# Attentional factorization machine on eight Trainium2 cores: the first group as two streams of 64 samples, and Gram matrices in four quarters of the array

## The chip, the cores and the metric

One Trainium2 chip. The same program runs on all 8 cores, each on its own 512 of the 4096 samples. The metric is the device time of the slowest core in microseconds. Engines are named as in the profile: PE is TensorE (PEld its weight loads), DVE VectorE, ACT ScalarE, POOL GpSimd, SP SyncE.

## What is computed

```python
linear_part = jnp.sum(lin_table[x], axis=1)                  # x: 4096 x 40 indices
embd = V_table[x]                                            # 4096 x 40 x 64
pw = embd[:, :, None, :] * embd[:, None, :, :]               # all pairs of fields
h = jax.nn.relu(jnp.einsum('bijk,ka->bija', pw, W1) + b1)    # W1: 64 x 64
scores = jnp.einsum('bija,ao->bijo', h, W2) + b2
probs = jax.nn.softmax(scores, axis=2)
weighted_embd = jnp.sum(jnp.sum(probs * pw, axis=2), axis=1)
return jax.nn.sigmoid(linear_part + weighted_embd @ Wf + bf)[:, 0]
```

Everything is float32. Pairs (i, j) and (j, i) have the same score, so 820 pairs per sample are enough. The sum of probs * pw against Wf needs, for each sample, the 40 x 40 matrix of dot products of its fields weighted by Wf: its Gram matrix.

## The kernel before

**Layout.** A core's 512 samples are 2 groups (g) of 2 halves (h) of 128. Tile `et` holds a group's embeddings turned: partition 64h + k, column 128 f + sample for field f. A pair of fields is one block of 128 columns for both halves, and 8 pairs (1024 columns) make a unit: 205 units in all, the first 102.5 of group 0.

**Gathers.** POOL issues one indirect DMA (L342) for each field and half of a group, 80 a group. Each fetches a row of 65 numbers for each of 128 samples, one sample a partition, into `raw`. Two are in flight: POOL waits for the landing of the last but one. Between gathers it runs a memset (L340) as filler, or, in group 1 at the gathers listed in `SQUARES_AT`, the two copies of a `square_run` (L312, L313), which place one row of finished scores in the 40 x 40 table `square`. Every 8 gathers complete a block of 4 fields. PE turns it with 4 transposes (`turn`, L368), ACT copies it to `et` (L444).

**A unit.** DVE multiplies fields (L556) into the ring `prod` of 6 units; rows run f = 0, 1, 2, ... with pairs (0..f, f), so that f + 1 pairs come with each new field. In group 0 the field that is multiplied with is read from PSUM, in group 1 from `et`. PE multiplies by W1 (`hidden`, L398), 4 matmuls of 64 rows and 64 columns of the array for each unit, one in each quarter; ACT applies bias and ReLU (L528). PE then multiplies by W2 (`scores`, L411), for two units together every second unit, into rows of a PSUM bank, which is read out when a block of units (`BLOCKS`) is complete: stage copy (L490), transposes (L372), copy to `seq` (L460).

**Gram matrices.** 11 parts a group. For a part ACT scales 12 samples' columns of `et` by Wf (`scale`, L482). PE then runs, for each of these samples and each half, one matmul of 64 rows by 40 columns that streams 40 columns (L386): half 0 in the upper left quarter of the array, half 1 in the lower right one. ACT copies the PSUM bank to `gram` (L472). Then 10 uses "gram" turn it (L377, copy to `dot` L465). Parts and these uses alternate between PSUM banks 6 and 7, as the field blocks do.

**Order.** PE and ACT work strictly in a written order: before unit u PE does what `FIELDS_AT`, `PARTS_AT`, `GRAM_AT` and `turn_of_batch` put at u. A turn of a field block waits at its place for its landing, and everything behind it waits too. ACT does scale (one unit ahead), then empties what PE filled at u, then exponentials, then ReLU of unit u. DVE does the products with softmax steps between them at units listed in `PARTS` (the steps of group 0 begin at unit 160 and wait for the squares). After the last product it adds up the linear part (L632) and finishes.

## Time and profile before

| | us |
|---|---|
| median of 3 runs | 441.98 (441.39 to 442.72) |
| the profiled execution | 440.16 |
| span of its slowest core (core 3) | 437.6 |
| shortest span of a core (core 6) | 432.1 |
| busy in the span: PE / DVE / ACT / POOL | 377.4 / 291.3 / 282.7 / 243.4 |
| PE share of the chain that ended last | 79% |

The profile is of core 3. The profiled execution's time is 2.6 us over its span. Busy shares are means over the whole run; the run has a start (to about 55 us) in which PE has gaps, a long middle, a stretch with Gram parts, and an end of about 20 us without matmuls of units.

### The profile page before, as it was taken

Reading aid. Unit: us, or ns where it says so; the run is one execution under the profiler, and the core shown is the slowest. Engines: PE = TensorE matmul, PEld = TensorE weight load, DVE = VectorE, ACT = ScalarE, POOL = GpSimd, SP = SyncE. Lnnn points to the kernel's source line nnn. Section 1 sums busy time; section 2 is a strip of 40 time slices with the busy share of each in tenths; the row PEclk is TensorE's granted clock in tenths of the full one; section 3 lists DMA queues with packets and bytes.
Section 4 is the critical chain, followed back from the end, with each engine's and each line's share of the span. In section 5 each row is a group of like instructions: output and inputs, shape, how many; then the busy total and the mean of one; then the engine's idle time right before and its main releaser. Section 6 shows DMA issues by size and latency. Waiting matters only on the chain.

```text
span 437.6 us, 10670 instructions; the slowest of 8 cores (432.1 to 437.6 us)
## 1 busy us (share of the span) xinstructions
PE 377.4 (86%) x3681; PEld 129.0 (29%) x3681; DVE 291.3 (67%) x353; ACT 282.7 (65%) x329; POOL 243.4 (56%) x447
## 2 busy tenths in 40 slices
PE   0223599999999999999999999999999999999930
PEld 0010122222212222222222222666535674332210
DVE  0231575698777777877888877433859964539975
ACT  1012356767777876778777877766688766678641
POOL 5777767777667777876789877782015000030310
PEclk9997889999999999999999999999999999999985
DMA  3111011111111110111000000000000000000000
GB/s 32 21 22 21 19 20 23 21 23 18 20 20 21 22 24 18 22 21 21 17 15 15 17 20 20 17 14 3 1 1 3 2 3 1 2 1 0 1 1 0
DMA packets 6538, 6.18 MB, mean 14 GB/s; under 512 B 3796, under 2 KB 3928, under 8 KB 6488
## 3 DMA queue, kind: packets, MB, share of 16 engines
q0 software_dynamic: 5120, 5.34, 6.8%
q8 instruction: 31, 0.51, 0.5%
q1 hardware_dynamic: 1368, 0.19, 0.3%
q14 instruction: 19, 0.16, 0.1%
HBM read 5.51 MB, written 0.00 MB: 13 GB/s over the span
## 4 chain that ended last, share of the span: by engine, by line
PE 79%; POOL 7%; issue 6%; DVE 5%; DMA 2%; ACT 1%; POOLq 0%; DVEq 0%; ACTq 0%
PE ps L398 43%; PE ps L411 21%; PE ps L386 9%; POOL raw L342 6%; PE ps L377 3%; PE ps L368 3%; POOL filled L340 2%; DVE prod L556 1%; PE ps L372 1%; DVE num L590 1%; DMA raw<-lin_first,idx 1%; DMA raw<-lin_last,idx 1%; DVE square L582 1%; DVE mx L580 0%; DVE square L587 0%
## 5 line engine op out<-in xcount | busy, mean ns | idle before, releaser
L528 ACT ACTIVATE hid<-ps,b_col 128x1024 f32<-128x1024 f32 x205 | 223.3, 1113 | 85.0 <-PE ps L398 80.1
L398 PE MATMUL ps<-prod,w 64*64 64x512 f32 x1640 | 216.5, 618 | 7.0 <-DVE prod L556 5.1
L556 DVE TENSOR_TENSOR prod<-et 128x1024 f32<-128x1024 f32 (+7 forms) x137 | 126.9, 961 | 54.3 <-PE ps L398 45.8
L556 DVE TENSOR_TENSOR prod<-et,ps 128x1024 f32<-128x1024 f32 (+7 forms) x138 | 122.9, 942 | 34.4 <-PE ps L398 22.7
L411 PE MATMUL ps<-hid,w_slot 128*32 128x512 f32 x820 | 111.0, 610 | 0.1
L342 POOL DMA_INDIRECT raw<-lin_first,idx x80 | 81.1, 1014 | 26.4 <-issue 21.5
L342 POOL DMA_INDIRECT raw<-lin_last,idx x80 | 81.5, 1019 | 25.4 <-issue 22.5
L398 PEld LDWEIGHTS ps<-prod,w 64*64 64x64 f32 x1640 | 52.3, 134 | 115.1 <-issue 111.3
L312 POOL COPY square<-seq 128x2 f32<-128x2 f32 (+34 forms) x77 | 24.1, 313 | 84.8 <-ACT seq L460 84.6
L340 POOL MEMSET filled<- 128x256 f32 x114 | 36.3, 318 | 17.8 <-issue 6.4
L386 PEld LDWEIGHTS ps<-scaled,et 64*40 64x40 f32 x1024 | 40.3, 159 | 16.2 <-issue 16.2
L368 PE MATMUL ps<-ident,raw 128*128 128x128 f32 x80 | 14.8, 315 | 34.1 <-DMA raw<-lin_last,idx 34.1
L386 PE MATMUL ps<-scaled,et 64*40 64x40 f32 x1024 | 42.7, 249 | 0.8 <-issue 0.7
L411 PEld LDWEIGHTS ps<-hid,w_slot 128*32 128x32 f32 x820 | 16.5, 108 | 85.5 <-issue 85.4
L444 ACT COPY et<-ps 128x512 f32<-128x512 f32 x20 | 11.7, 586 | 33.2 <-PE ps L368 19.7
L368 PEld LDWEIGHTS ps<-ident,raw 128*128 128x128 f32 x80 | 9.6, 155 | 51.6 <-issue 51.6
L313 POOL COPY square<-seq 128x2 f32<-128x2 f32 (+19 forms) x80 | 23.7, 297 | 0.0
L539 DVE TENSOR_REDUCE linp<-raw 128x2 f32<-128x8 f32 x20 | 3.2, 161 | 29.3 <-DMA raw<-lin_last,idx 29.3
L472 ACT COPY gram<-ps 104x480 f32<-104x480 f32 (+1 forms) x22 | 12.0, 547 | 14.5 <-PE ps L386 14.2
L322 POOL COPY square<-seq 128x88 f32<-128x88 f32 (+2 forms) x6 | 4.7, 784 | 19.3 <-ACT seq L460 19.3
L482 ACT ACTIVATE scaled<-et,wf_col 128x480 f32<-128x480 f32 (+1 forms) x22 | 14.8, 674 | 0.0
L377 PEld LDWEIGHTS ps<-ident,gram 104*128 104x128 f32 x80 | 10.4, 201 | 14.0 <-issue 14.0
(38 smaller groups left out, 99.1 us busy)
## 6 DMA issues: line engine op xcount, KB each, us to landing
raw<-lin_first,idx POOLq DMA_INDIRECT x80
raw<-lin_last,idx POOLq DMA_INDIRECT x80
idx<-x_idx SPq DMA_DIRECT2D x2, 40.0 KB, 2.4
ident<-sorting SPq DMA_DIRECT2D x1, 64.0 KB
w<-W SPq DMA_DIRECT2D x2, 16.0 KB
b_col<-b SPq DMA_DIRECT2D x2, 0.2 KB
w_col<-W SPq DMA_DIRECT2D x2, 0.2 KB
wf_col<-Wf SPq DMA_DIRECT2D x2, 0.2 KB
```

Of the source, the lines that this page charges most:

```text
L312: nc.gpsimd.tensor_copy(square[:, g, :, a:f, f], seq[:, :, q:q + n - 1])
L313: nc.gpsimd.tensor_copy(square[:, g, :, f, a:f + 1], seq[:, :, q:q + n]).then_inc(squared, 1)
L340: nc.gpsimd.memset(filled[:], 0.0).then_inc(fills, 1)
L342: nc.gpsimd.indirect_dma_start(out=raw[:, r // HALVES, ROW * (r % HALVES):ROW * (r % HALVES + 1)], out_offset=None, in_=(lin_first, lin_la ...
L368: mm = nc.tensor.transpose(ps[:, bank, P * j:P * (j + 1)], raw[:, FPC * i + j, 1:1 + HALVES * K], ident[:])
L377: mm = nc.tensor.transpose(ps[:, bank, P * j:P * j + GP], gram[0:GP, FPC * i + j:P * F:F], ident[0:GP, 0:GP])
L386: mm = nc.tensor.matmul(ps[K * h:K * h + F, bank, F * r:F * (r + 1)], et[half, g, b + r:F * P:P], scaled[half, n % 2, :, r], start=True, s ...
L398: mm = nc.tensor.matmul(ps[K * xy:K * (xy + 1), 2 * (u % 2) + h, :], w1[half, :], prod[half, u % RING, BANK * xy:BANK * (xy + 1)], start=T ...
L411: mm = nc.tensor.matmul(ps[32 * c:32 * c + 32, SCORE_BANKS[n % 2], :], w2_slot[:, 32 * t:32 * t + 32], hid[:, u % HRING, BANK * h:BANK * ( ...
L482: nc.scalar.activation(scaled[:, n % 2, :, 0:rows], et[:, g, :].rearrange("p (f b) -> p f b", b=P)[:, :, b:b + rows], ACT.Identity, scale= ...
L528: nc.scalar.activation(hid[:, u % HRING, :], z, ACT.Relu, bias=b1_col[:, 0:1]).then_inc(hid_ready, 1)
L556: ins = nc.vector.tensor_tensor(ring[:, at:at + P * n].rearrange("p (n c) -> p n c", c=P), et[:, g, P * a:P * (a + n)].rearrange("p (n c) ...
```

## The change

**Two streams.** Group 0 is gathered as two streams of 64 samples, 40 gathers each. Partitions 0 to 63 of a gather fetch field 2k and partitions 64 to 127 field 2k + 1 of the same 64 samples, so that 8 gathers now complete a block of 8 fields of 64 samples. A unit is counted in 16 cells of 64 columns: stream 0 is cells 0 to 819 (units 0 to 51.25), stream 1 the next 820, and group 1 is as before. In `et` the columns of group 0 lie by stream, field, sample. The indices are loaded by four DMAs of SP in place of two, and one of ACT. Copies out of a block to `seq` are split by stream and by the two cells that now share a step (4 of 64 partitions for each stream, where group 0 had 2 of 128 partitions). A row of group 0 is complete only when stream 1 has it, so the square runs move to later gathers: 19 at gathers 8 to 26, 18 at 44 to 61 (before: 22 at 2 to 23, 9 at 27 to 35, 7 at 50 to 56). The linear part of group 0 is summed by stream and its two partition halves are folded on PE.

**Gram parts.** 6 a group in place of 11, each of 12 samples of the first and 12 of the second 64 (the last of 4 and 4). Four matmuls a step, one in each quarter of the array, into both banks 6 and 7. ACT scales twice and copies twice for each part. A part must wait until both banks are emptied. The copy to `dot` is split into two of 64 partitions, since the halves of the second 64 samples come out exchanged.

```diff
+CELL = 64
+CELLS = UNIT * P // CELL
+STREAMS = ((0, 1), (0, 1), (1, 2))
-FIELDS_AT = ((0, 1, 3, 7, 15, 24, 32, 44, 58, 74), (90, 98, 100, 106, 111, 120, 130, 140, 151, 158))
-PARTS_AT = (tuple(range(146, 157)), tuple(range(167, 178)))
-GRAM_AT = (tuple(range(157, 167)), tuple(range(178, 188)))
-SQUARES_AT = tuple(range(2, 24)) + tuple(range(27, 36)) + tuple(range(50, 57))
+FIELDS_AT = ((0, 2, 8, 18, 32, 46, 50, 55, 63, 78), (90, 98, 100, 106, 111, 120, 130, 140, 151, 158))
+PARTS_AT = (tuple(range(150, 156)), tuple(range(166, 172)))
+GRAM_AT = (tuple(range(156, 166)), tuple(range(172, 182)))
+SQUARES_AT = tuple(range(8, 27)) + tuple(range(44, 62))
...
+            sp.dma_start(idx[0:CELL, 0, :], x_idx[0, 0:CELL, :]).then_inc(idx_loaded[0], 16)
+            sp.dma_start(idx[0:CELL, 1, :], x_idx[0, CELL:P, :]).then_inc(idx_loaded[1], 16)
+            sp.dma_start(idx[CELL:P, 1, 0:FH - HALVES], x_idx[0, CELL:P, HALVES:FH]).then_inc(idx_loaded[1], 16)
+            sp.dma_start(idx[:, 2, :], x_idx[1]).then_inc(idx_loaded[2], 16)
...
+                    stream, column = (2, r) if g else (2 * k // F, 2 * HALVES * (k % (F // 2)) + h)
...
-                    pe.wait_ge(scaled_ready, len(GRAM_PARTS) * g + n + 1)
+                    pe.wait_ge(scaled_ready, 2 * (len(GRAM_PARTS) * g + n + 1))
                     for r in range(rows):
-                        for h in range(HALVES):
-                            half = slice(K * h, K * (h + 1))
-                            mm = nc.tensor.matmul(ps[K * h:K * h + F, bank, F * r:F * (r + 1)], et[half, g, b + r:F * P:P],
-                                                  scaled[half, n % 2, :, r], start=True, stop=True)
+                        for s in range(2):
+                            for h in range(HALVES):
+                                half = slice(K * h, K * (h + 1))
+                                at = K * (h ^ s)
+                                mm = nc.tensor.matmul(ps[at:at + F, TURN_BANKS[s], F * r:F * (r + 1)],
+                                                      samples_of(g, s)[half, :, b + r], scaled[half, n % 2, s, :, r],
+                                                      start=True, stop=True)
...
+            pe.wait_ge(lin_summed, 1)
+            for stream in range(2):
+                mm = nc.tensor.matmul(ps[CELL * stream:CELL * (stream + 1), 3, 0:HALVES], fold[:],
+                                      lin_cells[:, HALVES * stream:HALVES * (stream + 1)], start=True, stop=True)
+            mm.then_inc(lin_folded, 1)
...
+                        for h in range(HALVES):
+                            to = seq[here, h, at:at + cells].rearrange("p (t v r e) -> p e t v r", v=4, r=FPC, e=2)
+                            for e in range(2):
+                                ins = nc.scalar.activation(to[:, e], src[CELL * e:CELL * (e + 1), h, first:until],
+                                                           ACT.Identity, bias=b2_col[here, 0:1])
...
-                    nc.scalar.copy(dot[:, g, FPC * i:FPC * (i + 1)], src).then_inc(emptied, 1)
+                    nc.scalar.copy(dot[0:K, g, FPC * i:FPC * (i + 1)], src[0:K])
+                    nc.scalar.copy(dot[K:P, g, FPC * i:FPC * (i + 1)], src[K:P, :, ::-1]).then_inc(emptied, 1)
...
-                    nc.scalar.copy(gram[0:GP, F * b:F * (b + rows)], ps[0:GP, bank, 0:F * rows]).then_inc(emptied, 1)
+                    for s in range(2):
+                        at = F * (P // 2 * s + b)
+                        ins = nc.scalar.copy(gram[0:GP, at:at + F * rows], ps[0:GP, TURN_BANKS[s], 0:F * rows])
+                    ins.then_inc(emptied, 1)
...
-                nc.scalar.activation(scaled[:, n % 2, :, 0:rows],
-                                     et[:, g, :].rearrange("p (f b) -> p f b", b=P)[:, :, b:b + rows],
-                                     ACT.Identity, scale=wf_col[:, 0:1]).then_inc(scaled_ready, 1)
+                for s in range(2):
+                    nc.scalar.activation(scaled[:, n % 2, s, :, 0:rows], samples_of(g, s)[:, :, b:b + rows],
+                                         ACT.Identity, scale=wf_col[:, 0:1]).then_inc(scaled_ready, 1)
...
+            act.dma_start(idx[CELL:P, 0, 0:FH - HALVES], x_idx[0, 0:CELL, HALVES:FH]).then_inc(idx_loaded[0], 16)
...
+            nc.vector.tensor_tensor(fold[:], ident[:, 0:CELL], ident[:, CELL:P], ALU.add).then_inc(fold_ready, 1)
...
-            nc.vector.tensor_reduce(linear[:].rearrange("p (g h) -> p g h", g=G), linp[:], AX_X, ALU.add).then_inc(last, 1)
+            nc.vector.tensor_reduce(lin_cells[:].rearrange("p (s h) -> p s h", h=HALVES),
+                                    linp[:, 0].rearrange("p h (s i) -> p s h i", s=2), AX_X, ALU.add).then_inc(lin_summed, 1)
+            nc.vector.tensor_reduce(linear[:, HALVES:2 * HALVES], linp[:, 1], AX_X, ALU.add).then_inc(linear_ready, 1)
...
+                    dve.wait_ge(lin_folded, 1)
+                    nc.vector.tensor_copy(linear[:, 0:HALVES], ps[:, 3, 0:HALVES]).then_inc(linear_ready, 1)
```

Products follow the cells: a segment is up to 16 cells of one row of one stream, so group 0 has 177 products in place of 138, over the same columns.

## Rows read from the trace of the kernel before

**Rows 1.** The page's chain that ended last, by line.
```profile
PE ps L398 43%; PE ps L411 21%; PE ps L386 9%; POOL raw L342 6%; PE ps L377 3%; PE ps L368 3%; POOL filled L340 2%; DVE prod L556 1%; PE ps L372 1%; DVE num L590 1%; DMA raw<-lin_first,idx 1%; DMA raw<-lin_last,idx 1%; DVE square L582 1%; DVE mx L580 0%; DVE square L587 0%
```
**Rows 2.** A window at the start: length, busy time of each engine, clock, DMA.
```profile
50.00:60.00 10.00, 5.38 (x28) 1.59 (x32) 3.60 (x6) 2.81 (x3) 6.80 (x11) 0.66 0.11 22
```
**Rows 3.** Timeline of PE: the turns of field blocks 2 and 3 of group 0.
```profile
41.21 1.09 PE L368 MATMUL ps<-ident,raw 128*128 128x128 f32 x4 [6.71 <-DMA raw<-lin_last,idx]
...
54.62 1.09 PE L368 MATMUL ps<-ident,raw 128*128 128x128 f32 x4 [5.04 <-DMA raw<-lin_last,idx]
```
**Rows 4.** Chain in order of time: scores after unit 7; two units, their scores.
```profile
57.63 1.59 PE ps L411 x8
...
71.75 1.88 PE ps L398 x16
73.63 0.99 PE ps L411 x8
```
**Rows 5.** Groups by line and form: count, busy us, mean ns, idle before.
```profile
L528 ACT ACTIVATE hid<-ps,b_col 128x1024 f32<-128x1024 f32 x205 | 223.3, 1113 | 85.0 <-PE ps L398 80.1 <-issue 2.7 <-remote 1.0
L398 PE MATMUL ps<-prod,w 64*64 64x512 f32 x1640 | 216.5, 618 | 7.0 <-DVE prod L556 5.1 <-ACT hid L528 1.0 <-issue 0.2
...
L556 DVE TENSOR_TENSOR prod<-et,ps 128x1024 f32<-128x1024 f32 x70 | 83.7, 1218 | 18.7 <-PE ps L398 17.4 <-issue 0.9
...
L386 PE MATMUL ps<-scaled,et 64*40 64x40 f32 x1024 | 42.7, 249 | 0.8 <-issue 0.7
...
L482 ACT ACTIVATE scaled<-et,wf_col 128x480 f32<-128x480 f32 x20 | 13.7, 686 | 0.0
...
L472 ACT COPY gram<-ps 104x480 f32<-104x480 f32 x20 | 11.2, 559 | 13.4 <-PE ps L386 13.1
L465 ACT COPY dot<-ps 128x320 f32<-128x320 f32 x20 | 8.5, 427 | 2.3 <-PE ps L377 2.3
...
L460 ACT ACTIVATE seq<-ps,b_col 128x256 f32<-128x256 f32 x10 | 4.2, 477 | 0.0
...
L556 DVE TENSOR_TENSOR prod<-et,ps 128x128 f32<-128x128 f32 x10 | 2.8, 283 | 2.7 <-issue 1.7 <-PE ps L398 1.0
```
**Rows 6.** Timeline of POOL: gathers 0, 32, 48, 56, 64 of group 1.
```profile
137.31 0.95 POOL L342 DMA_INDIRECT raw<-lin_first,idx  x1 [0.37 <-issue]
...
191.37 0.97 POOL L342 DMA_INDIRECT raw<-lin_first,idx  x1 [0.35 <-issue]
...
222.77 0.95 POOL L342 DMA_INDIRECT raw<-lin_first,idx  x1 [0.37 <-issue]
...
241.62 1.77 POOL L342 DMA_INDIRECT raw<-lin_first,idx  x1
...
258.11 0.95 POOL L342 DMA_INDIRECT raw<-lin_first,idx  x1 [0.17 <-issue]
```
**Rows 7.** Timeline of DVE: where products of group 1 begin.
```profile
198.95 1.77 DVE L556 TENSOR_TENSOR prod<-et 128x128 f32<-128x128 f32 x5
```
**Rows 8.** Timeline of PE: turn of field block 7 of group 1.
```profile
265.84 0.66 PE L368 MATMUL ps<-ident,raw 128*128 128x128 f32 x4
```
**Rows 9.** Core 0, line L368, 200 to 300 us: idle before it, and times.
```profile
  DMA raw<-lin_last,idx: 1.6, 2
```
**Rows 10.** Chain in order of time: Gram parts of group 1.
```profile
333.79 1.67 PE ps L386 x45
...
350.20 1.82 PE ps L386 x46
...
367.76 1.00 PE ps L411 x8
```
**Rows 11.** Timeline of weight loads: eight of one unit.
```profile
48.49 0.21 PEld L398 LDWEIGHTS ps<-prod,w 64*64 64x64 f32 x8 [0.84 <-issue]
```
**Rows 12.** Windows of the gram-turn stage and of the parts (columns as in rows 2).
```profile
310.00:333.00 23.00, 23.00 (x194) 9.59 (x194) 16.19 (x20) 18.48 (x28) 6.05 (x17) 1.00 0.01 2
333.00:367.00 34.00, 34.00 (x644) 22.27 (x640) 26.11 (x31) 24.96 (x34) 0.89 (x4) 1.00 0.01 3
```

More of the change, by code:

```diff
@@ L77, in attentional_fm @@
     GP = K * (HALVES - 1) + F
-    GRAM_PARTS = [(b, min(GRAM_ROWS, P - b)) for b in range(0, P, GRAM_ROWS)]
+    GRAM_PARTS = [(b, min(GRAM_ROWS, P // 2 - b)) for b in range(0, P // 2, GRAM_ROWS)]
     assert GRAM_ROWS * F <= BANK
@@ L90, in attentional_fm @@
     SEGMENTS = []
-    for g, f, a, n, q in RUNS:
-        while n:
-            m = min(n, SEGMENT - q % SEGMENT)
-            SEGMENTS.append((g, f, a, m, q))
-            a, n, q = a + m, n - m, q + m
+    cell = 0
+    for stream, (g, width) in enumerate(STREAMS):
+        for f, a, n in runs_of(g, F):
+            while n:
+                m = min(n, (SEGMENT - cell % SEGMENT) // width)
+                SEGMENTS.append((stream, f, a, m, cell))
+                a, n, cell = a + m, n - m, cell + width * m
+    assert cell == CELLS * NU
+    STARTS = (0, PAIRS, 2 * PAIRS)
+    LEAD, GAP = 20, 28
     BASE = [sum(BLOCKS[:n]) for n in range(NB + 1)]
@@ L149, in attentional_fm @@
         slot_ready = sem("slot_ready")
-        idx_loaded = [sem(f"idx_loaded{g}") for g in range(G)]
+        idx_loaded = [sem(f"idx_loaded{i}") for i in range(len(STREAMS))]
         landed_free = [sem(f"landed_free{i}") for i in range(FREE)]
@@ L190, in attentional_fm, with banks_before @@
         TURNS = [use for use in ORDER if use[0] != "block"]
+        BANK_OF = {}
+        for use in TURNS:
+            if use[0] != "part":
+                BANK_OF[use] = TURN_BANKS[len(BANK_OF) % 2]
         def bank_of(use):
-            return SCORE_BANKS[use[1] % 2] if use[0] == "block" else TURN_BANKS[TURNS.index(use) % 2]
+            return SCORE_BANKS[use[1] % 2] if use[0] == "block" else BANK_OF[use]
+        def banks_before(use):
+            if use[0] == "block":
+                return []
+            past = TURNS[:TURNS.index(use)]
+            last = [[e for e in past if e[0] == "part" or BANK_OF[e] == bank] for bank in TURN_BANKS
+                    if use[0] == "part" or BANK_OF[use] == bank]
+            return [uses[-1] for uses in last if uses]
         def events_at(u):
@@ L201, in freed, with field_block, samples_of @@
         def freed(use):
-            if use[0] == "block" or TURNS.index(use) < 2:
-                return 0
-            return done(*TURNS[TURNS.index(use) - 2])
+            return max([done(*b) for b in banks_before(use)], default=0)
         def read_by_products(use):
-            before = TURNS.index(use) - 2
-            if use[0] == "block" or before < 0 or TURNS[before][:2] != ("fields", 0):
-                return 0
-            return len([s for s in SEGMENTS if s[0] == 0 and s[1] // FPC <= TURNS[before][2]])
+            return max([len([s for s in SEGMENTS if STREAMS[s[0]][0] == 0 and field_block(s[0], s[1]) <= b[2]])
+                        for b in banks_before(use) if b[:2] == ("fields", 0)], default=0)
+        def field_block(stream, f):
+            return f // FPC if stream == 2 else NET // 2 * stream + f // (2 * FPC)
+        def samples_of(g, s):
+            if g == 0:
+                return et[:, g, :].rearrange("p (s f b) -> p s f b", s=2, b=P // 2)[:, s]
+            return et[:, g, :].rearrange("p (f s b) -> p s f b", s=2, b=P // 2)[:, s]
         def block_of(u):
@@ L320, in square_rectangle @@
                 for h in range(HALVES):
-                    pairs = seq[:, h, UNIT * first:UNIT * end].rearrange("p (i j) -> p i j", j=UNIT)
+                    pairs = seq[:, h, seq_at(UNIT * first):seq_at(UNIT * end)].rearrange("p (i j) -> p i j", j=UNIT)
                     nc.gpsimd.tensor_copy(square[:, 1, h, rows, EARLY:F], pairs)
@@ L543, in product @@
             def product(number):
-                g, f, a, n, q = SEGMENTS[number]
-                dve.wait_ge(emptied, done("fields", g, max(f, a + n - 1) // FPC))
-                u = q // UNIT
-                end = (q + n - 1) // UNIT
+                stream, f, a, n, cell = SEGMENTS[number]
+                g, width = STREAMS[stream]
+                dve.wait_ge(emptied, done("fields", g, field_block(stream, max(f, a + n - 1))))
+                end = (cell + width * n - 1) // CELLS
                 if end >= RING:
@@ L622, in _ @@
             for number in range(len(SEGMENTS)):
-                g, f, a, n, q = SEGMENTS[number]
-                while summed < G * NET and summed <= NET * g + max(f, a + n - 1) // FPC:
+                stream, f, a, n, cell = SEGMENTS[number]
+                g, width = STREAMS[stream]
+                while summed < G * NET and summed <= NET * g + field_block(stream, max(f, a + n - 1)):
                     linear_part(*divmod(summed, NET))
```

104 lines of the change are left out of this document (67 added, 37 removed).

## The prediction

> **What bounds the kernel now.** I read first the chain that ended last. It runs on PE: W1 matmuls, W2 matmuls, then the Gram matmuls (L386, 9% of 437.6 us: 39 us) and, at the start, gathers (L342) [rows 1]. The start is read from windows and PE's turns: between 50 and 60 us PE is busy 5.38 us at a granted clock of 0.66 of 2.4 GHz, so part of it at 1.2 GHz [rows 2], and at 41.2 and 54.6 us PE had idled 6.7 and 5.0 us for a landing [rows 3]. After that two units take 1.88 + 0.99 = 2.87 us of PE, 1.44 a unit [rows 4]; DVE, ACT and POOL wait for it.
>
> **Start.** A block of fields lands each 54.62 - 41.21 = 13.4 us [rows 3]. Before, 4k fields of 128 columns give 4k(4k+1)/2 pairs, in units 1.25, 4.5, 9.75, 17 for k = 1 to 4. After, 8k fields of 64 columns give 2.25, 8.5, 18.75, 33. So PE, which before resumed with unit 7 after the turn at 54.6 and had work from then on, will resume with unit 8 after the turn at 41.2 (41.5 with some 0.3 us for the extra index DMAs: POOL's first gather waits for two of them). Blocks 3 and later are then due later than they land (block 3 at unit 18, 10 units x 1.44 + 42.6 + 1.5 = 58.5 us, against 54.9). Unit 8 starts at 41.5 + 1.1 turn [rows 3] + 0.6 copy (480 columns take 0.56) + 0.7 product (512 columns, by the fit below) = 44 us. Before, it came behind the turn, unit 7 and two units' scores, at 57.63 + 1.59 = 59.2 [rows 4]: 15 us earlier. I take 1.5 off, because DVE's many short products in block 2 keep PE from running ahead.
> DVE: 39 more products. From 283 ns for 128 columns and 1218 for 1024, an instruction costs 150 ns plus 1.04 a column [rows 5]: 6 us more over 102 units. That is about 1.37 us a unit with two products in it, against PE's 1.44, so it is nearly hidden; if PE got faster it would not be.
> ACT: a block leaves in 4 copies of 256 a stream, not 2 (477 ns each, [rows 5]), +0.95 us; block 1, with both streams, takes 8 smaller ones, at most +2.9. ReLU was idle 85 us over 205 units, 0.4 a unit, so that is recovered within some units; I take 2 us of PE stall in all. So at unit 96 PE is 11.5 us ahead.
>
> **Group 1's gathers.** This is where I expect the start's gain to go. POOL needs 54.1 us for gathers 0 to 31, 1.69 each; but 18.85 for 48 to 55 (six squares) and 16.5 for 56 to 63 (one square) [rows 6]. Two equations give 2.0 us with a memset and 2.5 with a square there. What changed is DVE: from 198.95 us it multiplies group 1, both operands in SBUF [rows 7]. The turn of block 7 was at 265.8 us [rows 8], while its last gather was issued before 258.1 [rows 6]: 7 us of slack. On core 0 PE already waited 1.6 us for landings here [rows 9]. After: (a) PE asks for it 11.5 us sooner; (b) DVE starts group 1 at 198.95 - 11.5 = 187.5, so 10 more gathers cost 2.0, not 1.69: +3 us; (c) 18 squares stand at gathers 44 to 61, where 7 stood: 11 x 0.5 = +5.5 us. Gather 64 comes at 258.1 + 8.5 = 266.6 and the turn, which waits for the landing, at 267 or 268, less what an idling DVE gives back. I take 2 us later than before on core 3, and for the slowest core 2.5. So of the start nothing is left at unit 140: **+2.5 us**. What waits behind that turn is all of PE's order, then ReLU and DVE's ring.
>
> **Gram parts.** Before, a part of 48 records (24 matmuls, two records each) takes 1.67 to 1.82 us [rows 10], 36 ns from record to record; each record lasts 249 ns [rows 5], so they overlap. How many quarters overlap at this size no row shows. Bounds for 96 records: at the old pitch 3.5 us; if four quarters run in the time of two, 1.75. The nearest row is L398's: its eight records of 512 columns in four quarters take 0.94 us a unit while one lasts 0.62, and eight weight loads of 134 ns are all through in 0.21 [rows 4, 5, 11], so issue is no limit at 18 ns and quarters work at once. I take 1.75.
> But ACT then sets the pace: ReLU 1.11, two scales of 0.69, two copies of 0.56 [rows 5], 3.6 us; before it was 24.96 us for 11 units, 2.27, where the rows add to 2.36 [rows 12], so about 3.5. PE needs 1.75 + 1.44 = 3.2. The wait for both banks costs nothing more: the two copies take 1.1 us while PE does a unit's W1 (0.94) and, every second time, two scores (0.99). A group: before 333.79 to 368.8, 35.0 us for 11 units [rows 10]; after 5 x 3.5 + 2.3 for the last part (4 samples twice, estimated as ReLU and four copies of 0.3) + 5 plain units x 1.44 = 27.0. **-8.0 us a group, -16.0.**
> The Trainium skill, TensorEngine Tiling (Array Packing), "Instruction Overhead", speaks against it: about 60 cycles for each matmul however few columns it streams, and not to take a tiling factor from a dimension that is already small. By that, 25 ns a record, 2.4 us a part as an estimate, PE would pace at 3.8 and the saving be some 3 us smaller. No row here shows a record pitch under 36 at 40 columns.
>
> **The rest.** Twenty copies to dot become forty of the same length, 427 ns [rows 5]. In the first gram-turn stage ACT was busy 18.5 of 23 us [rows 12]; ten more, 4 us, bring it level with PE: +1.0. Squares: POOL ends the gathers about 9 us later, and has 22 square runs to do before the first softmax step at unit 160, which comes 5 us sooner; DVE may stand there while PE uses its lead: +1. The linear part: one more small reduction and a copy on DVE, whose chain sets the end: +0.4 by my estimate; the fold matmuls and the index DMAs of SP lie in idle time. GRAM_AT and PARTS_AT move with the parts and cost nothing themselves.
>
> **Sum.** -16.0 + 2.5 + 1.0 + 1.0 + 0.4 = -11.1 on the profiled execution's 440.16 (span 437.6 + 2.6): 429.1. It lies 1.8 under the median of 441.98, so 430.9; I say **431**.
>
> **Rivals.** *A: the gathers keep up* (the squares cost less than 0.5 each, or DVE's slack lets POOL go faster, or the squares' place matters little). For: the rate of 1.69 holds with squares while DVE works on group 0. Against: [rows 6, 9]. Then the start's 11.5 stay in place of +2.5: 14 less, 417. Half of it gives 424.
> *B: the pitch at 40 columns lies between the bounds*, at 27 ns: part 2.6, unit 4.0 instead of 3.5, 11 parts: +6, 437. The skill's rule would land near here. For: nothing short runs in four quarters now. Against: [rows 11].
> *C: slower.* At 40 columns the four quarters give nothing, pitch 36: a part 3.5 us, a unit 3.5 + 1.44 + 0.3 for the single set of banks = 5.25; a group 5 x 5.25 + 2.8 + 7.2 = 36.3 against 35.0. The sum is then +2.6 + 2.5 + 2.4 = +7.5, 449. It decides where the pitch passes about 32 ns. For: 36 ns is near what 40 columns took with two quarters, and if both were limited by one shared path it would stay. Against: L398's four quarters [rows 4, 5].
> *D: no change*, from a pitch near 31 or gathers 10 us later than I think.
>
> **Numbers.** Forecast 0.55 (its own range 425 to 437), A 0.18, B 0.12, C 0.09, D and the like 0.06. The range 419 to 440 leaves out C and the far end of A. Under 0.3% (1.3 us) a measurement of this kernel can't tell a change. Faster: 0.55 + 0.18 + 0.10 = 0.83; slower 0.12; same 0.05.
>
> **What would show it.** Turn of block 2 at 41.5 and unit 8 at 44. PE idle before turns of group 1 waiting for landings, some 10 us in all, block 7's turn at 266 to 269: if it is at 255, A. A part's 96 records in 1.8 us: right; 2.5, B; 3.5, C. ACT without idle time in the parts, about 3.5 us a unit. Gathers 44 to 61 at 2.5 us each. L465 x40. Wrong altogether if PE waits for ACT or DVE in group 0, or for squares at unit 160 for long.

## The result and the profile after

The changed kernel takes 446.12 us, median of 5 runs (445.79 to 461.14), against 441.58 us for 5 runs of the kernel before on the same chip. The ratio is 1.010, 95% interval 1.0065 to 1.0135: slower by 1%, where 431 was predicted. Runs in which one die ran at a lower clock are left out of all ratios, and where too few are left for a ratio, single runs are given.

The profiled execution took 446.88 us. Spans and clocks of the cores, after:

```profile
core 0: 445.2 us, clock 0.955
...
die 0 (median of its cores): 442.2 us, clock 0.960
die 1 (median of its cores): 437.6 us, clock 0.960
```

Before, the medians of the dies were 435.5 and 432.6 us at clocks of 0.970 and 0.976. All cores are later; the rows below are of the slowest, core 0. From the page of after the line of the chain that ended last, then three groups by line and form (columns as in [rows 1, 5]; L403 is the gather that was L342, L463 W1, L450 the Gram matmul):

```profile
POOL raw L403 21%; PE ps L463 11%; DMA raw<-lin_first,idx 7%; POOL filled L401 6%; PE ps L450 6%; PE ps L476 5%; DMA raw<-lin_last,idx 4%; POOL square L367 2%; PE ps L438 2%; POOL square L368 2%; DVE prod L652 1%; ACT gram L564 1%; ACT scaled L576 1%; DMA idx<-x_idx 1%; DVE square L678 1%
```
```profile
L450 PE MATMUL ps<-scaled,et 64*40 64x40 f32 x1024 | 28.0, 280 | 7.8 <-ACT et L515 2.3 <-ACT gram L564 2.1 <-ACT dot L555 1.7
...
L555 ACT COPY dot<-ps 64x320 f32<-64x320 f32 x20 | 8.4, 421 | 0.2
L553 ACT COPY dot<-ps 64x320 f32<-64x320 f32 x20 | 8.3, 413 | 2.3 <-PE ps L438 2.2
```

The chain that was PE's [rows 1] now runs back through POOL: gathers, their fillers and the squares between them, 21 + 6 + 2 + 2%, with the landings another 11%. The Gram matmuls keep PE busy for 14.7 us less (42.7 to 28.0), and the time is longer nevertheless. PE's waits, core 0 (waited for: us in total, times, longest):

```profile
PE ps L429 <- DMA raw<-lin_last,idx: 31.0, 5, 16.9
...
PE ps L463 <- DVE prod L652: 7.5, 4, 2.5
PE ps L463 <- ACT hid L622: 5.9, 5, 2.0
```

To see where time went, I took from both traces the start of each unit's ReLU on all 8 cores, and the median over the cores (us; the difference is after minus before):

| unit | 8 | 64 | 96 | 120 | 140 | 145 | 156 | 165 | 188 | 204 |
|---|---|---|---|---|---|---|---|---|---|---|
| before | 61.1 | 146.9 | 194.8 | 233.1 | 264.8 | 272.1 | 308.0 | 327.9 | 387.9 | 413.5 |
| after | 47.1 | 138.0 | 189.2 | 234.6 | 271.2 | 277.9 | 313.9 | 337.4 | 392.0 | 418.1 |
| difference | -14.0 | -8.9 | -5.6 | +1.5 | +6.4 | +5.8 | +5.9 | +9.5 | +4.1 | +4.6 |

There is a lead of 14.0 us at the start. 8.4 of it are lost by unit 96, in group 0, and 12.0 more by unit 140, in the gathers of group 1. Group 0's parts (145 to 156) bring nothing, and its gram turns (156 to 165) cost 3.6. Only from 165 on does the new Gram half win, 5.4. The stages do not line up to the unit: unit 166 still has a gram turn of group 0 before and none after. With its 0.8 us (2.2 for the unit against 1.44 for a plain one) counted where it belongs, group 0's Gram stage loses 2.9 us and group 1's wins 4.6.

**Unit 8 to 96.** Timeline of ACT and of PE around two block copies, core 0:

```profile
92.92 2.03 ACT L547 ACTIVATE seq<-ps,b_col 64x256 f32<-64x256 f32 x4
...
143.50 3.17 ACT L547 ACTIVATE seq<-ps,b_col 64x160 f32<-64x160 f32 x8
```
```profile
96.34 1.09 PE L463 MATMUL ps<-prod,w 64*64 64x512 f32 x8 [0.94 <-ACT hid L622]
...
148.06 1.09 PE L463 MATMUL ps<-prod,w 64*64 64x512 f32 x8 [1.98 <-ACT hid L622]
149.08 1.69 PE L476 MATMUL ps<-hid,w_slot 128*32 128x512 f32 x8
150.70 2.96 PE L463 MATMUL ps<-prod,w 64*64 64x512 f32 x16
```

Four copies stand in a row, or eight, and ReLU waits behind them; PE has nothing to start and stands. Behind the wait of 1.98 us sixteen W1 records take 2.96 us instead of 1.95, at a granted clock of 0.65 from 150 to 154 us: the wait is paid a second time in the clock.

PE also waits behind the turn of field block 3, core 0:

```profile
63.34 0.66 PE L429 MATMUL ps<-ident,raw 128*128 128x128 f32 x4
...
65.41 2.22 PE L463 MATMUL ps<-prod,w 64*64 64x512 f32 x16 [1.42 <-DVE prod L652]
```
```profile
64.84 3.81 DVE L652 TENSOR_TENSOR prod<-et,ps 128x256 f32<-128x256 f32 x5 [5.80 <-ACT et L515]
```

DVE had stood for 5.80 us, since it needed the block that PE had not yet turned. The turns of blocks 2, 3 and 4 are placed at units 8, 18 and 32, and their fields are needed from 8.5, 18.75 and 33 on; the kernel before placed its turns at 7, 15 and 24, for needs at 9.75, 17 and 26.25. All 8 cores have the wait of 1.4 us behind block 3, and six of them one of 1.2 us behind block 4. By the traces of all cores, PE waited for DVE for 2.4 us between units 8 and 64 (before: 0.2), and for ReLU for 2.9 us between units 8 and 96 (before: nothing).

**Unit 96 to 140.** Timelines of PE, POOL and DVE, core 0: two turns of field blocks, and what POOL does ahead of block 7.

```profile
235.34 1.08 PE L429 MATMUL ps<-ident,raw 128*128 128x128 f32 x4 [5.14 <-DMA raw<-lin_last,idx]
...
272.34 1.09 PE L429 MATMUL ps<-ident,raw 128*128 128x128 f32 x4 [2.15 <-DMA raw<-lin_last,idx]
```
```profile
262.40 0.97 POOL L403 DMA_INDIRECT raw<-lin_first,idx  x1 [0.15 <-issue]
263.38 0.85 POOL L367 COPY square<-seq 128x70 f32<-128x70 f32 x1
264.11 1.23 POOL L368 COPY square<-seq 128x72 f32<-128x72 f32 x1
265.49 0.97 POOL L403 DMA_INDIRECT raw<-lin_last,idx  x1 [0.15 <-issue]
```
```profile
262.73 2.51 DVE L652 TENSOR_TENSOR prod<-et 128x1024 f32<-128x1024 f32 x2 [0.69 <-PE ps L463]
```
A window of 7 us from 234 us, core 0 (columns as in [rows 2]):
```profile
234.00:241.00 7.00, 5.66 (x28) 1.71 (x28) 2.13 (x3) 2.52 (x3) 5.97 (x10) 0.55 0.12 20
```

PE waits for landings twice, 5.14 and 2.15 us. Between 225 and 300 us it waited so for 4.5 to 9.4 us on each core, before for 0 to 1.6. And the granted clock is 0.55 in the window with the first: nearly the lower level, 1.2 GHz. A square's copy takes 1.23 us while DVE runs a product with both operands in SBUF.

**The parts.** PE's timeline, core 0: the first three parts of group 0, then parts of group 1.

```profile
289.62 1.48 PE L450 MATMUL ps<-scaled,et 64*40 64x40 f32 x52 [0.70 <-ACT scaled L576]
291.41 0.42 PE L450 MATMUL ps<-scaled,et 64*40 64x40 f32 x6 [0.31 <-issue]
...
298.79 2.61 PE L450 MATMUL ps<-scaled,et 64*40 64x40 f32 x95 [2.28 <-ACT et L515]
...
304.09 2.49 PE L450 MATMUL ps<-scaled,et 64*40 64x40 f32 x96
...
347.69 2.46 PE L450 MATMUL ps<-scaled,et 64*40 64x40 f32 x94
...
351.98 2.50 PE L450 MATMUL ps<-scaled,et 64*40 64x40 f32 x96
...
355.87 2.44 PE L450 MATMUL ps<-scaled,et 64*40 64x40 f32 x94 [0.52 <-ACT gram L564]
```

A part takes 2.5 us, 23.5 ns from record to record, and two parts with their units take 355.87 - 347.69 = 8.18, 4.1 us each. (The 25.8 ns of some expectations below are a part's 2.47 us divided by 96; from the first start to the last it is 23.5.) In group 0 the first part stands in pieces, and from the first to the second it is 9.2 us.

Windows of the gram-turn stage of group 0 and of the parts of group 1, core 0:

```profile
318.00:341.00 23.00, 22.48 (x173) 8.96 (x176) 15.22 (x16) 21.12 (x34) 4.19 (x18) 1.00 0.01 2
341.00:366.00 25.00, 22.17 (x588) 14.06 (x584) 18.86 (x27) 21.35 (x35) 2.09 (x3) 0.93 0.01 3
```

Between units 145 and 156 PE stood for 4.7 us, mean of the 8 cores, where it had stood for 0.4: 2.0 for ACT's copy of the turned block (`et`), 1.4 for the copies that empty both banks (`gram`), 0.7 for the scales, 0.4 in pauses without a releaser. Between 156 and 165 it stood for 2.2 us (before: 0), 1.7 of them for the copies to `dot`; from 165 to 188 for 1.5 us (before: 0), for `gram`.

### The profile page after: what moved, and what is told of

Its sections match the earlier page's. It is cut to its first block, busy times and chain, and to the rows that moved or that the text cites. A ratio compares the mean times of both kernels' runs of the same rounds, so it can differ in the third digit from the quotient of the medians.

```text
span 445.2 us, 10803 instructions; the slowest of 8 cores (435.5 to 445.2 us)
## 1 busy us (share of the span) xinstructions
PE 372.3 (84%) x3685; PEld 118.4 (27%) x3685; DVE 292.3 (66%) x395; ACT 295.4 (66%) x367; POOL 247.6 (56%) x448
## 4 chain that ended last, share of the span: by engine, by line
POOL 31%; PE 26%; issue 21%; DMA 12%; DVE 5%; ACT 3%; POOLq 1%; DVEq 0%; ACTq 0%
POOL raw L403 21%; PE ps L463 11%; DMA raw<-lin_first,idx 7%; POOL filled L401 6%; PE ps L450 6%; PE ps L476 5%; DMA raw<-lin_last,idx 4%; POOL square L367 2%; PE ps L438 2%; POOL square L368 2%; DVE prod L652 1%; ACT gram L564 1%; ACT scaled L576 1%; DMA idx<-x_idx 1%; DVE square L678 1%
## 5 line engine op out<-in xcount | busy, mean ns | idle before, releaser
L463 PE MATMUL ps<-prod,w 64*64 64x512 f32 x1640 | 218.9, 635 | 14.9 <-DVE prod L652 7.5
L652 DVE TENSOR_TENSOR prod<-et,ps 128x1024 f32<-128x1024 f32 (+14 forms) x177 | 123.8, 767 | 37.2 <-ACT et L515 21.1
L403 POOL DMA_INDIRECT raw<-lin_first,idx x80 | 81.7, 1021 | 28.9 <-issue 22.3
L403 POOL DMA_INDIRECT raw<-lin_last,idx x80 | 80.0, 1000 | 24.7 <-issue 21.8
L463 PEld LDWEIGHTS ps<-prod,w 64*64 64x64 f32 x1640 | 53.6, 137 | 130.9 <-issue 127.2
L367 POOL COPY square<-seq 128x2 f32<-128x2 f32 (+34 forms) x77 | 26.4, 343 | 84.0 <-ACT seq L540 83.8
L450 PE MATMUL ps<-scaled,et 64*40 64x40 f32 x1024 | 28.0, 280 | 7.8 <-ACT et L515 2.3
L450 PEld LDWEIGHTS ps<-scaled,et 64*40 64x40 f32 x1024 | 26.2, 195 | 18.5 <-issue 18.4
L368 POOL COPY square<-seq 128x2 f32<-128x2 f32 (+19 forms) x80 | 26.2, 329 | 0.0
L564 ACT COPY gram<-ps 104x480 f32<-104x480 f32 (+1 forms) x24 | 11.1, 515 | 11.8 <-PE ps L450 9.5
L681 DVE TENSOR_REDUCE den<-square 128x20 f32<-128x800 f32 (+3 forms) x8 | 7.9, 987 | 15.1 <-ACT square L589 15.1
```

Source lines behind the costliest of these rows:

```text
L367: nc.gpsimd.tensor_copy(square[:, g, :, a:f, f], seq[:, :, at:at + n - 1])
L368: nc.gpsimd.tensor_copy(square[:, g, :, f, a:f + 1], seq[:, :, at:at + n]).then_inc(squared, 1)
L403: nc.gpsimd.indirect_dma_start(out=raw[:, r // HALVES, ROW * (r % HALVES):ROW * (r % HALVES + 1)], out_offset=None, in_=(lin_first, lin_la ...
L450: mm = nc.tensor.matmul(ps[at:at + F, TURN_BANKS[s], F * r:F * (r + 1)], samples_of(g, s)[half, :, b + r], scaled[half, n % 2, s, :, r], s ...
L463: mm = nc.tensor.matmul(ps[K * xy:K * (xy + 1), 2 * (u % 2) + h, :], w1[half, :], prod[half, u % RING, BANK * xy:BANK * (xy + 1)], start=T ...
L652: ins = nc.vector.tensor_tensor(ring[:, at:at + wide * n].rearrange("p (n c) -> p n c", c=wide), et[:, g, first + wide * a:first + wide * ...
```

## The experiments

The experiments ran on three further chips, and the gathers' pace was not the same in the profiles of each, so a kernel is compared with the kernel before on its own chip. Unit times are, as above, medians over 8 cores of the profiled execution.

### One half of the change at a time

*gram_alone*: the kernel before, with the Gram matrices and their stages of the changed kernel.

```diff
-PARTS_AT = (tuple(range(146, 157)), tuple(range(167, 178)))
+PARTS_AT = (tuple(range(150, 156)), tuple(range(166, 172)))
...
+                        for s in range(2):
+                            for h in range(HALVES):
...
+                                at = K * (h ^ s)
+                                mm = nc.tensor.matmul(ps[at:at + F, TURN_BANKS[s], F * r:F * (r + 1)],
```

> The kernel before with the Gram parts of the change alone (four quarters, both banks, PARTS_AT and GRAM_AT of the change). Theory 1 (read from the trace of the changed kernel: 25.8 ns from record to record, a wait for both banks on every second part, a stall at the turn of block 8): the second group's stretch gains some 8 us, the first group's loses 3 to 6, so 437 to 440 us. Theory 2 (the parts are only slow because the late gathers push them into the softmax): 426 to 430 us.

444.35 us against 444.49, ratio 0.9994 (0.9962 to 1.0026): no difference. Both expectations missed. The record pitch was 23.4 ns. From 145 to 156 it took 37.1 us, from 156 to 165 23.4, from 165 to 188 54.6; the changed kernel took 36.0, 23.5 and 54.6. So the Gram stages are the same without the streams.

*streams_alone*: the changed kernel with two-quarter Gram matmuls, 12 parts a group at 145 to 156 and 167 to 178.

```diff
-PARTS_AT = (tuple(range(150, 156)), tuple(range(166, 172)))
+PARTS_AT = (tuple(range(145, 157)), tuple(range(167, 179)))
...
```

> The changed kernel with the Gram matrices as before (two quarters, one bank at a time; 12 parts, since a part stays within one stream). Theory 1 (the start gains 14 us, ACT's block copies take 8 of them by unit 96 and the gathers of group 1 another 12 by unit 140): unit 140 at 268 to 272 us on the median core and 446 to 451 us in all. Theory 2 (two streams are harmless by themselves): unit 140 at 255, 430 us.

446.74 us, ratio 1.0051 (1.0028 to 1.0074); unit 8 at 47.3, unit 140 at 271.7, as expected by theory 1. The streams bring their lead and lose it all before a Gram part has run. From 156 to 165 it took 20.0 us, as the kernel before did, so the 3.5 us more of the gram turns belong to the Gram half. Neither half wins by itself.

### The gathers of group 1

*squares_later*: the 18 square runs leave the gathers 44 to 61 and go behind the last one.

```diff
-SQUARES_AT = tuple(range(8, 27)) + tuple(range(44, 62))
+SQUARES_AT = tuple(range(8, 27))
```

> The changed kernel with the 18 square runs of gathers 44 to 61 moved behind the last gather (memsets as filler in their place). Theory 1 (a square costs 0.5 us more than a memset while DVE multiplies from SBUF): turn of block 7 some 7 us earlier, 264 in place of 271 on the median core, total 438 to 442. Theory 2 (the rate is DMA's or the indirect instruction's own): turn within 1 us, total 445 to 449.

The profiled execution took 438.69 us and one more 437.45, where the kernel before had 444.49. The turn of block 7 came at 264.1 and unit 140 at 265.9, as theory 1 said, against 271.7 for unit 140 in streams_alone on that chip: the squares there cost some 6 us.

*psum_fields*: blocks 0 to 5 of group 1 are multiplied, for their early segments, with the field still in PSUM, as group 0 does. So DVE has one operand in SBUF, not two. A bank with such a field is turned into again only when its products have read it.

```diff
+FROM_PSUM = 6
...
-                if g == 0:
-                    field = ps[:, bank_of(("fields", 0, field_block(stream, f))), wide * (f % UNIT):wide * (f % UNIT + 1)]
+                if g == 0 or (f < FPC * FROM_PSUM and a < EARLY):
+                    field = ps[:, bank_of(("fields", g, field_block(stream, f))), wide * (f % (BANK // wide)):wide * (f % (BANK // wide) + 1)]
```

> The changed kernel with DVE reading the second factor of group 1's products from PSUM for the fields of blocks 0 to 5 (units 102 to 140), as it does in group 0. Theory 1 (POOL's gathers and copies are slowed by DVE instructions with both operands in SBUF): gathers 32 to 63 of group 1 at 1.65 to 1.7 us each in place of 2.2 to 2.4, turn of block 7 at 255 to 258, total 432 to 437. Theory 2 (POOL is slowed by something else, its square copies or DMA): gathers as before, total within 1 us of 446.

436.77 us, ratio 0.9813 (0.9773 to 0.9853): faster than the kernel before, by an edit that is in neither half of the change. The changed kernel was not run on this chip; its halves took 444.35 and 446.74 there. Unit 140 came at 262.7, 9.0 us earlier than in streams_alone; PE's waits for landings between units 96 and 140 fell to 1.3 us, mean of the cores, from 8.4 in the changed kernel. Gathers 32 to 63 took 1.84 us each, against 2.24; the turn of block 7 at 260.9 was later than the 255 to 258 expected. Line L403 in after and the same line in this kernel, POOL of core 0, 196 to 262 us: count, shortest, median and longest of a gather's issue in ns.

```profile
L403 POOL DMA_INDIRECT raw<-lin_first,idx x15: 952/973/2027, 195.4 to 256.7; - x15
L403 POOL DMA_INDIRECT raw<-lin_last,idx x15: 952/973/1733, 197.2 to 260.3; - x15
```
```profile
L410 POOL DMA_INDIRECT raw<-lin_first,idx x19: 949/968/1922, 195.5 to 261.2; - x19
L410 POOL DMA_INDIRECT raw<-lin_last,idx x18: 949/967/1613, 197.5 to 259.1; - x18
```

30 gathers in 66 us against 37. The copies of the squares, core 0, 226 to 270 us, in after and in psum_fields (each line ends with the first of its forms):

```profile
L368 POOL COPY square<-seq x18: 218/268/1228, 225.8 to 266.9; 128x40 f32<-128x40 f32 x1, 128x42 f32<-128x42 f32 x1, 128x44 f32<-128x44 f32 x1, 128x46 f32<-128x46 f32 x1
L367 POOL COPY square<-seq x17: 274/546/1328, 228.8 to 266.5; 128x40 f32<-128x40 f32 x1, 128x42 f32<-128x42 f32 x1, 128x44 f32<-128x44 f32 x1, 128x46 f32<-128x46 f32 x1
```
```profile
L374 POOL COPY square<-seq x14: 276/302/326, 226.2 to 249.0; 128x46 f32<-128x46 f32 x1, 128x48 f32<-128x48 f32 x1, 128x50 f32<-128x50 f32 x1, 128x52 f32<-128x52 f32 x1
L375 POOL COPY square<-seq x14: 216/226/240, 226.3 to 249.2; 128x48 f32<-128x48 f32 x1, 128x50 f32<-128x50 f32 x1, 128x52 f32<-128x52 f32 x1, 128x54 f32<-128x54 f32 x1
```

With one operand in PSUM no copy takes over 326 ns; with both in SBUF the longest takes 1328 ns, about as long as a product of DVE (2.51 us for two, above). The issue of a gather is stretched too: in psum_fields it is 0.97 us while products read PSUM, and goes to 1.92 where block 6 brings the other form back:

```profile
249.62 0.97 POOL L410 DMA_INDIRECT raw<-lin_first,idx  x1 [0.16 <-issue]
...
253.05 1.92 POOL L410 DMA_INDIRECT raw<-lin_first,idx  x1 [0.37 <-issue]
```
```profile
249.76 1.22 DVE L659 TENSOR_TENSOR prod<-et,ps 128x1024 f32<-128x1024 f32 x1 [0.82 <-PE ps L470]
...
251.79 2.36 DVE L659 TENSOR_TENSOR prod<-et 128x1024 f32<-128x1024 f32 x2 [0.73 <-PE ps L470]
```

The memsets between the gathers, which read nothing, take 0.31 to 0.33 us in either. The Trainium skill, SBUF — State Buffer, "Who interferes with whom", has this rule: a DVE instruction with two SBUF inputs contends with a GpSimd instruction that reads SBUF, not with one that only writes it, and the contention is an exclusive lock. By it the copies wait and the memsets don't; the trace agrees, 1.2 against 0.32 us.

*psum_before*: the same edit in the kernel before.

> The kernel before with DVE reading the second factor of group 1's products from PSUM for the fields of blocks 0 to 5, as in psum_fields. Theory 1 (the gathers of group 1 already hold the kernel before back on some cores and chips): gathers 32 to 63 at 1.65 to 1.75 us; unit 140 up to 6 us earlier where it was late, total 1 to 6 us below the kernel before on this chip, ratio 0.987 to 0.998. Theory 2 (the kernel before is bound by PE alone): gathers faster, total unchanged.

441.56 us, ratio 0.9932 (0.9899 to 0.9965). Its ratio lies in the expected range. Unit 140 came at 264.6, where pitch_two below, which is the kernel before up to there, had 269.5 on the same chip. So the gathers held the kernel before too.

*before_again*, *after_again*: both kernels unchanged, profiled on a third chip.

> The kernel before, profiled on the same chip as the three runs beside it. Theory 1 (gathers set the pace of group 1, so chips with slower gathers are slower): where gather 64 of group 1 comes later than 260.5 us, unit 140 comes later than 264.8 as well. Theory 2 (PE alone sets the pace of the kernel before): unit 140 at 264 to 265 whatever the gathers do.

> The changed kernel, profiled on the same chip as its variants. Both theories: some 1% over the kernel before, ReLU of unit 8 some 14 us earlier, of unit 96 5 to 6 us earlier, of unit 140 5 to 7 us later.

The profiled executions took 446.52 us before and 445.44 after. One more run of the changed kernel took 445.47; seven more of the kernel before had a median of 445.01. So on this chip no difference is seen, but the runs of the changed kernel are too few to say that there is none. On this chip the kernel before began gather 64 of group 1 at 267.4 us, against 260.5 on the first (medians over the cores), and its unit 140 came at 270.9, 6 us later, as theory 1 said. The changed kernel's unit 96 came 8.0 us earlier than before on this chip, and its unit 140 only 1.2 later, where 5 to 7 was expected. What the change loses to the gathers, the kernel before has mostly lost there already. That the 1% depends on the chip is likely by this, and not shown; the fate of the lead is the same on each: unit 140 came at 271.2 to 273.4 in after, streams_alone, after_again and pitch_four (below, the changed kernel up to there), on four chips.

### ACT and the places of the parts

*copies_spread*: the block copies wait in a list and leave one ahead of each ReLU; what is left leaves ahead of the next bank that ACT empties.

```diff
             def empty(use):
+                some_copies(99)
...
+                                copies.append((to[:, e], src[CELL * e:CELL * (e + 1), h, first:until], b2_col[here, 0:1]))
+                    pending.extend([c + (i == len(copies) - 1,) for i, c in enumerate(copies)])
+                    some_copies(1)
...
+                some_copies(1)
...
```

> The changed kernel with ACT's 2 to 10 copies out of a block (L547, L540) put one before each of the following units' ReLUs instead of all at once. Theory 1 (each burst of 2 to 3.2 us of copies holds a ReLU back and with it PE, and one at a time they fit in ACT's idle 0.4 us a unit): unit 96 at 183 to 185 us in place of 189, and since the gathers then make PE wait longer, no more than 2 us of it left at unit 140, total 442 to 446. Theory 2 (the 8 us lost between units 8 and 96 are DVE's shorter products): unit 96 within 1 us of the changed kernel.

Unit 96 at 186.0, against 190.0 in after_again: some 4 of the 8.4 us are the bursts. PE's waits for ReLU between units 8 and 96 fell from 2.9 us, mean of the cores, to 0.2; its waits for DVE stayed, 2.3 us against 2.6. But unit 140 came at 274.2, and the total was 453.69, ratio 1.0241 (1.015 to 1.0333). The expected 442 to 446 missed: an earlier group 1 only waits longer for its fields, 13.3 us of landings between units 96 and 140 against 8.2. Why it ends 8 us above the changed kernel is open in part: 2.1 us had come by unit 140, and 1.8 more came between units 188 and 204, 27.8 us against 26.0.

*parts_spaced*: the six parts at every second unit.

```diff
-PARTS_AT = (tuple(range(150, 156)), tuple(range(166, 172)))
-GRAM_AT = (tuple(range(156, 166)), tuple(range(172, 182)))
+PARTS_AT = ((144, 146, 148, 150, 152, 154), (166, 168, 170, 172, 174, 176))
+GRAM_AT = ((156, 157, 158, 159, 160, 161, 162, 163, 164, 165), (178, 179, 180, 181, 182, 183, 184, 185, 186, 187))
```

> The changed kernel with a Gram part at every second unit (144, 146, ... 154 and 166, 168, ... 176) instead of at every unit, and group 1's gram turns at 178 to 187. Theory 1 (beside the 25.8 ns pitch, each part pays for waiting until both banks are empty, and the first group's parts for meeting ACT's backlog at the turn of block 8): a part then costs its 2.47 us alone, 3 to 6 us gained in the two groups together, total 440 to 443. Theory 2 (PE's records alone make the stretch): within 1.5 us of the changed kernel.

452.2 us, ratio 1.0183 (1.0117 to 1.0248): both missed. PE, core 0, first and third part:

```profile
285.51 2.24 PE L450 MATMUL ps<-scaled,et 64*40 64x40 f32 x84 [2.11 <-ACT scaled L576]
288.05 0.46 PE L450 MATMUL ps<-scaled,et 64*40 64x40 f32 x9 [0.30 <-issue]
288.81 0.37 PE L450 MATMUL ps<-scaled,et 64*40 64x40 f32 x3 [0.30 <-issue]
289.02 4.23 PE L463 MATMUL ps<-prod,w 64*64 64x512 f32 x16
...
301.71 2.47 PE L450 MATMUL ps<-scaled,et 64*40 64x40 f32 x94 [0.72 <-ACT scaled L576]
```

These parts now wait for their own scales, placed one unit ahead, and behind the waits the clock is at its lower level: 0.50 from 289 to 294 us, sixteen W1 records in 4.23 us.

*tuned*: psum_fields, copies_spread and the turn of block 8 at unit 149 together.

```diff
-FIELDS_AT = ((0, 2, 8, 18, 32, 46, 50, 55, 63, 78), (90, 98, 100, 106, 111, 120, 130, 140, 151, 158))
+FIELDS_AT = ((0, 2, 8, 18, 32, 46, 50, 55, 63, 78), (90, 98, 100, 106, 111, 120, 130, 140, 149, 158))
...
```

> The changed kernel with three repairs: fields from PSUM (as psum_fields), block copies one at a time (as copies_spread), and the turn of block 8 of group 1 at unit 149, ahead of the parts, in place of 151. Theory 1 (with the gathers freed, what is gained earlier is kept): unit 96 at 184 to 186, unit 140 at 257 to 260, first group's parts 2 us shorter, total 428 to 433, ratio 0.965 to 0.975. Theory 2 (spreading the copies costs by itself, as its total of 453 suggested): 437 to 442.

435.22 and 438.84 us, against 444.54: above the 428 to 433 expected. Unit 140 at 261.0, 1.7 earlier than in psum_fields on another chip: once the gathers are relieved, the spread copies seem to keep something. It is no better than psum_fields in total (unit 204 at 411.0 against 409.8), as it too takes 28.2 us from 188 to 204, where psum_fields takes 26.0. Moving the turn put its landing wait of 2.38 us, core 0, ahead of the parts in place of the wait inside them, and from 145 to 156 it was 37.0 us, no less.

### What sets the pitch

*pitch_four*: the changed kernel with 20 columns streamed and 40 loaded in group 0, 40 streamed and 20 loaded in group 1, so half of each Gram matrix is left out.

```diff
+                                cols, outs = (F // 2, F) if g == 0 else (F, F // 2)
+                                mm = nc.tensor.matmul(ps[at:at + outs, TURN_BANKS[s], F * r:F * r + cols],
+                                                      samples_of(g, s)[half, 0:outs, b + r], scaled[half, n % 2, s, 0:cols, r],
```

> The changed kernel, where the matmuls of group 0's Gram parts stream 20 columns in place of 40 and those of group 1 load 20 columns of weights in place of 40 (a part of the Gram matrices is left out). Theory 1 (a floor per record, whatever it streams): 25 to 26 ns from record to record in both groups, 2.47 us a part. Theory 2 (the pitch is the streaming and loading of 40 columns in quarters that get in each other's way): 13 to 20 ns in at least one group, 1.3 to 1.9 us a part.

PE, core 0: a part of group 0 and one of group 1; then the loads of either group, count and shortest, median and longest in ns.

```profile
295.38 2.44 PE L451 MATMUL ps<-scaled,et 64*40 64x20 f32 x96
...
342.67 1.99 PE L451 MATMUL ps<-scaled,et 64*20 64x40 f32 x96
...
349.95 1.96 PE L451 MATMUL ps<-scaled,et 64*20 64x40 f32 x96
```
```profile
L451 PEld LDWEIGHTS ps<-scaled,et x325: 149/196/205, 283.8 to 300.0; 64*40 64x40 f32 x163
...
L451 PEld LDWEIGHTS ps<-scaled,et x317: 108/115/158, 339.9 to 351.6; 64*20 64x20 f32 x159
```

Half the streamed columns change next to nothing (23.1 ns from record to record); half the loaded columns give 18.1 ns. That is theory 2. With parts of 1.96 us two units of group 1 took 349.95 - 342.67 = 7.28 us, 3.6 each, where the changed kernel takes 4.1: the length of the part sets the pace of a unit there.

*pitch_two*: the same cut in the kernel before.

> The kernel before (two quarters) with the same two cuts: group 0 streams 20 columns, group 1 loads 20. Theory 1 (floor per record of some 25 ns): the pitch falls from 36 to 25 or 26 ns where streaming or loading was what took 36, not below. Theory 2 (no floor): 18 to 22 ns in at least one group. If it stays at 36 in both, 40 columns were not what set it.

About 35 ns with 20 streamed and 35.8 with 20 loaded, against 36.2: in two quarters neither counts.

```profile
348.79 1.92 PE L387 MATMUL ps<-scaled,et 64*20 64x40 f32 x48
```

In two quarters a quarter takes its next pair of load and matmul after 2 x 36 = 72 ns. With 20 loaded columns four quarters do the same, 4 x 18.1 = 72; with 40 they take 4 x 23.5 = 94. I read this as loads of different quarters getting in each other's way; no run separates it from another limit on loads. The Trainium skill, TensorE: Matmul & The Clock Gate, "Step-by-step: what each phase is for", lets the time of a load scale with the number of its columns. The trace agrees in direction: loads of 40 columns took 196 ns with 20 columns streamed, loads of 20 took 115 ns.

## Why the prediction was wrong

Of the 15.6 us between the forecast's -11.1 and the measured +4.5, the Gram stages are the greater part: -16.0 + 1.0 was forecast for them and -1.7 measured, 13.3 us. The gathers of group 1 have 3.9 us more. The steps in the order of the prediction:

**Start: right.** 15 us were predicted for unit 8; 14.0 measured.

**1.5 us for DVE and "I take 2 us of PE stall in all": too small.** These terms were to leave 11.5 us at unit 96; 5.6 were left, so 8.4 were lost and not 3.5. I had recovered the longer copies from ReLU's idle time, summed over the run. They stand in one row of 2 or 3.2 us, longer than PE's lead of a unit or so; copies_spread shows some 4 of the 8.4 us. Another 2.2 us is PE waiting for DVE, not for its short products but behind the turns of blocks 3 and 4, placed less than or just one unit ahead of their need; the prediction looked only at whether the blocks had landed. PE's waits grew by 4.9 us in all between units 8 and 96; the rest of the 8.4 includes the lower clock behind them and is not divided.

**"+2.5 at unit 140": the mechanism was right, the slack wrong.** Measured +6.4. POOL's lateness came out near, in part by luck: gather 64 of group 1 began at 267.3 against 260.5, medians over the cores, +6.8 where I had 8.5. But 2.4 of it had come by gather 0, for which I had no term, and only 4.4 came behind it, where the squares and DVE's earlier start were to bring the 8.5. For DVE I had counted 10 gathers in 11.5 us; at 1.69 us each they are 7, +2.1 and not +3. What failed was "7 us of slack", counted on core 3 alone [rows 6, 8]. By the medians block 7's turn stood at 263.0, 2.5 us behind the start of gather 64, and cores 0, 5 and 7 waited for landings already (core 0: [rows 9]). So nearly all of the 6.8 reached PE, whatever the lead. A wait of PE was also priced at its own length: the mean clock fell from about 0.975 to 0.960, at most 0.015 x 440 = 6.6 us over the whole run.

**"I take 1.75" for 96 records: wrong, 2.47.** This is rival B: 23.5 ns, below its 27. The nearest row that I chose, L398's [rows 4, 11], has loads of 64 columns that run together, but sixteen for a unit; the Gram part needs 96 in 2.5 us. The 60 cycles of the Trainium skill (TensorEngine Tiling (Array Packing), "Instruction Overhead"), at 2.4 GHz 25 ns, came close to 23.5, but pitch_four went to 18.1 ns a record with 40 columns streamed: 25 ns are not a floor for a record here.

**"But ACT then sets the pace", "about 3.5 us": wrong, 4.1.** PE sets it: a part of 2.47 us and a unit of 1.44 are 3.9 already. And every second part waits 0.5 us for both banks behind 1.03 us of copies (L564), which I had costed at nothing, because W1 was to cover them. Where one unit's W1 alone stands between two parts, its 0.94 us is shorter than the copies; where two scores stand there too, no wait is left. In pitch_four, with parts of 1.96 us, a unit took 3.6.

**"-8.0 us a group": nothing in group 0's parts, and in group 1 4.6 to 5.4.** The same sum does not hold for both groups. In group 0 gathers, landings and the turn of block 8 still run among the parts. Before, that turn alternated banks with the parts; now a part needs both, so it waits for the turn's copy, which stands behind ReLU and two scales (2.28 us at 298.79, 2.0 on the mean core). With 1.4 us for both banks, 0.7 for the scales and pauses of 0.3 us inside parts, PE stood 4.3 us longer than before between units 145 and 156. The clock also fell: core 0 was granted 0.91 there, where it had 1.00. gram_alone shows the same without the streams: 37.1 us from unit 145 to 156 against 35.9 before. Moving the turn did not help: in tuned a landing wait of 1.7 us, mean of the cores, took its place.

**"Dot copies +1.0": 3.6 in group 0.** ACT is busy 21.12 of 23 us, where it had 18.48 [rows 12]. I had said level with PE, but PE stood for 2.2 us, 1.7 of them for the copies to dot. A likely reason is that the exponentials come in one piece of 0.87 us, and next to a full engine each piece is a delay; no run tried it. In group 1, where they are absent, the gram turns cost nothing extra: 2.2 us a unit in either kernel.

**Squares at unit 160, linear part.** The +1.0 for the squares lies in the gram turns' stage, where PE's waits name ACT and not DVE; no cost of it is seen. From 188 to 204 it was 26.1 against 25.6 us, where 0.4 was predicted for the linear part behind it.

The sum of what was measured: -14.0 + 8.4 + 12.0 - 0.6 + 0.1 + 3.6 - 5.4 + 0.5 = +4.6 us; the medians differ by 4.5. Rival C named the right side by luck, with the wrong mechanism: four quarters do work at once. Rival B had the pitch and the unit of 4 us right, but its 437 rests on the same lead and the same saving in both groups. The range ended at 440 because I let "nothing left of the start" stand as its worst case. It was not: work added to POOL ahead of a landing without slack turns a lead into a deficit.

## What to carry over

- Before moving work earlier, find what is next on the path and ask how much it can be hurried; here every microsecond won in front of the gathers of group 1 was waited away (copies_spread), and the useful edit was at the gathers themselves (psum_fields, 1.9% faster than the kernel before).
- A DVE product with both operands in SBUF slowed POOL's copies and the issue of its gathers; take one operand from PSUM where it is there anyway.
- When units come earlier, move the turns that feed them as well: ask for each how far it stands ahead of its need, and not only whether its data have landed (not tried here).
- Count a burst on an in-order engine against the lead of the engine behind it, not against its idle time of the whole run; and price a pause of PE at more than its length.

## What the hardware showed

- Two quarters: a pair of load and matmul every 35 to 36 ns, with 20 or 40 columns loaded or streamed. Four quarters: 18.1 ns with 20 loaded columns, 23.5 with 40, and 23.1 with 40 loaded and 20 streamed.
- POOL: a copy of 0.23 to 0.3 us becomes 1.2 to 1.3, a gather's issue of 0.97 us up to 2.0, beside a DVE product with two SBUF operands.
- Chips seem to differ: the kernel before reached gather 64 of group 1 at 260.5 us on one and at 267.4 on another, in one profiled execution each.
- Inside Gram parts of group 0 PE paused between records for 0.31 to 0.39 us, with no releaser in the trace: two or three times on three cores of after, none on the other five, and one or two pauses of this kind on three cores of the kernel before. In group 1, after the gathers had ended, there was one such pause, of 0.27 us on one core. The cause was not tried.
